# Sublayer 3 of a decoder: attention with decay, its probabilities computed key by key

## The chip, the cores and the metric

The kernel runs on one core of a Trainium2 chip. A core has a matrix engine (TensorE, written PE for its products and PEld for its weight loads), a vector engine (VectorE, DVE), a scalar engine (ScalarE, ACT) and GpSimd (POOL); SyncE (SP) issues transfers. SBUF is the core's working memory with 128 partitions, PSUM the eight banks of 128 x 512 f32 into which TensorE writes. The metric is the device time of one execution in microseconds, lower is better.

## The reference

A decoder of twelve sublayers in turn updates x (4 sequences of 512 tokens, 256 columns) by x + f(layernorm(x)). Sublayer 3 (counted from 0) is attention with 16 heads of 16 columns. Its keys and values come from a latent of 64 columns, and its scores are scaled by a decay that falls with the distance between query and key:

```python
q = x @ W_q;  k = x @ W_k;  v = x @ W_v
latent_kv = (k + v) @ W_down_kv                 # 64 columns
k_rec = heads(latent_kv @ W_up_k);  v_rec = heads(latent_kv @ W_up_v)
scores = einsum('bhqd,bhkd->bhqk', heads(q), k_rec) / sqrt(d)
decay = exp(-0.01 * abs(t[:, None] - t[None, :]))
attn = softmax(scores * decay, axis=-1)
out = einsum('bhqk,bhkd->bhqd', attn, v_rec)    # heads side by side again
return out @ W_o
```

So every score is multiplied by its decay before the maximum of its row is known, and that maximum is taken over the multiplied scores.

## The kernel before

Each engine has an instruction list of its own, written out in the program's text; semaphores order the engines against each other. Every sublayer is a set of such lists (`pe`, `act`, `dve`, `pool`), and they follow one another. No scheduler reorders anything: what stands first in an engine's list is done first. Sublayer 3 is the only user of the function `attention`; sublayers 4, 6, 7 and 9 use `turned_attention`.

**Sublayer 3, `attention`.** One pass treats one sequence: 64 units, each a head h and a block t of 128 queries. For a unit TensorE makes the scores of 128 queries against 512 keys in one PSUM bank (L362; weights `att_qs`, moving `ks`, three banks in rotation). VectorE multiplies them by the decay and takes the row maximum in one custom instruction, which writes to SBUF (L516, `att_sd`), followed by a read of its accumulator; then it negates the maximum (L519). ScalarE computes the exponentials into `att_p` with that as bias (L445). The values' product needs the keys on the partitions, so TensorE turns the tile by four 128x128 products with an identity (L375), six units later; ScalarE (L454) or VectorE (L532) in turn copies the turned tile out of PSUM to `att_pt`; and TensorE multiplies it with the values, a head's 16 columns and a column of ones for the sum (L386), eight units behind the score. At the end of a pass the result is turned back (L409), divided by the sums (L481, L484), turned (L414), copied (L470, L488), multiplied with W_o (L419), and added to x (L550).

Queries and keys are kept as a high and a low part. For each pair of heads a row block is built in PSUM by products with selection matrices (`sel`, L297 to L305) and copied to `att_qs` and `ks`. In the unit loop stand also the jobs of the next sequence: turning its normalised x, k + v (`s0`, `s1`), the latent, q and k (`JOBS`, through one bank). The four passes are a loop of three and a last one without such jobs.

**Sublayers 4, 6, 7 and 9, `turned_attention`.** Here scores are made twice for a pair of units. First the natural product, queries on the partitions (`maxima_pair`, L779), of which only the row maxima are kept (L971, one reduction over both banks of a pair). Four heads' maxima form a quad; they are turned by TensorE (job `m`, L751), copied to a row (`turn_mrow`), and moved by DMAs on ScalarE's queue (L893) into one row of `turn_qs`, so that the second product, with the keys on the partitions (`turned_pair`, L804), has the maximum already subtracted. Its exponentials (L904, 128 x 1024 at once) go to `turn_pt` and are the moving operand of the values' product as they stand (L824); nothing of them is turned. The natural products run 24 units (LEAD, 12 pairs) ahead of the turned ones. Three pairs of banks rotate between both kinds, bank 6 holds values, and bank 7 serves all jobs one after another. Tables say behind which unit a job stands: `NEXT` and `START` for the preparation of the following sequence, `LAST` for the end of the sequence before, `MAXIMA` for the quads. The heads' rows are put into place by 13 DMAs for each half on SP's queue (L1097, L1099), and before a group of sublayers begins ScalarE's queue issues loads of constant rows (L848). `natural(b, i)` gives the unit whose natural product stands at step i.

## Time and profile before

| | |
|---|---|
| median of three timed runs | 4767.88 us (4746.19, 4767.88, 4768.93) |
| profiled execution | 4753.68 us |
| span of its trace | 4751.7 us |
| PE busy | 3795.7 us (80%) |
| DVE busy | 2614.2 us (55%) |
| ACT busy | 1938.6 us (41%) |
| POOL busy | 1065.5 us (22%) |
| sublayer 3 | from 1491 to 2169 us |
| PE, DVE, ACT busy in it | 625.51, 369.65, 308.47 us |
| granted clock in it | 0.95 |

The busy shares are over the whole kernel, which goes through twelve sublayers with different limits; for one sublayer the stretch has to be cut out, as in the last three lines. The granted clock is that of TensorE: 1.0 stands for 2.4 GHz, 0.5 for 1.2 GHz. A row of the timeline gives an instruction's start and length; instructions of one line that follow one another closely are merged into a row with a count. In the groups by line, the last column is the idle time of the engine ahead of these instructions and who ended it.

### The profile page before, as it was taken

To read this page: it belongs to the slowest core of one execution; us is meant where nothing else is said; L and a number is where in the kernel's file an instruction comes from. 1 tells how busy PE (TensorE), PEld (TensorE's weight loads), DVE (VectorE), ACT (ScalarE), POOL (GpSimd) and SP (SyncE) were. 2 spreads that over 40 slices of the span, in tenths; PEclk is the share of its full clock that TensorE was granted. 3 is DMA by queue.
4 is the path that set the end of the run, shared out by engine and by line. 5 is a ranking of instruction groups with operands and counts; after the bars stand their busy time and mean duration, and the time that the engine had idled before them with its cause. 6 is when DMAs were issued, how large, how long until landed. Compare 5 with 4: busy or idle time off the path is not lost.

```text
span 4751.7 us, 52012 instructions
## 1 busy us (share of the span) xinstructions
PE 3795.7 (80%) x16600; PEld 2030.4 (43%) x16600; DVE 2614.2 (55%) x4814; ACT 1938.6 (41%) x2994; POOL 1065.5 (22%) x1073
## 2 busy tenths in 40 slices
PE   6888888888655999996787894888887977877775
PEld 3444444445322444442234563554335644552224
DVE  5868788794332555565564323456653224536775
ACT  5758586682111544452443121444551113432220
POOL 5656566561000000002120231000001320012111
PEclk9989898899855999997887896899996987988896
DMA  2000000001000000003333114333324134310000
GB/s 86 1 1 0 1 0 0 0 0 51 16 0 15 1 0 0 0 1 49 48 47 124 46 46 100 42 42 46 50 28 148 45 77 64 42 29 18 9 0 18
DMA packets 85163, 153.46 MB, mean 32 GB/s; under 512 B 12188, under 2 KB 45964, under 8 KB 83916
## 3 DMA queue, kind: packets, MB, share of 16 engines
q1 hardware_dynamic: 72224, 125.24, 13.3%
q0 software_dynamic: 7488, 20.46, 1.4%
q10 hardware_dynamic: 5228, 5.10, 0.8%
q8 instruction: 102, 1.67, 0.2%
q14 instruction: 121, 0.99, 0.1%
HBM read 78.16 MB, written 16.52 MB: 20 GB/s over the span
## 4 chain that ended last, share of the span: by engine, by line
PE 57%; DVE 16%; issue 11%; DVEq 4%; DMA 4%; ACT 3%; SPq 1%; POOL 1%; POOLq 1%; ACTq 0%
PE ps L1972 6%; PE ps L1195 5%; PE ps L1205 4%; PE ps L824 4%; PE ps L1990 3%; PE ps L386 3%; PE ps L779 3%; PE ps L804 2%; DVE turn_negm L971 2%; PE ps L762 2%; DMA turn_qs<-turn_mrow 2%; DVEq L1341 1%; DVEq L1335 1%; DVE xn L74 1%; PE ps L742 1%
## 5 line engine op out<-in xcount | busy, mean ns | idle before, releaser
L971 DVE TENSOR_REDUCE turn_negm<-ps 128x2 f32<-128x1024 f32 (+3 forms) x512 | 516.4, 1019 | 290.7 <-PE ps L788 160.2
L904 ACT ACTIVATE turn_pt<-ps 128x1024 f32<-128x1024 f32 (+3 forms) x512 | 436.3, 866 | 491.3 <-PE ps L813 225.2
L93 POOL TENSOR_TENSOR vareps<-mv,epsilon 128x4 f32<-128x4 f32 x56 | 12.0, 214 | 1536.1 <-DVE mv L66 1535.0
L1205 PE MATMUL ps<-dist_wt,dist_vp 128*128 128x512 f32 x512 | 275.3, 691 | 84.0 <-DVE ctx_seq L1345 84.0
L779 PE MATMUL ps<-turn_ks,turn_qs 64*128 64x512 f32 (+3 forms) x1024 | 249.2, 483 | 85.8 <-DMA turn_qs<-zeros 44.4
L804 PE MATMUL ps<-turn_qs,turn_ks 64*128 64x512 f32 (+3 forms) x1024 | 222.8, 435 | 100.4 <-DMA turn_qs<-turn_mrow 52.4
L1972 PE MATMUL ps<-mix_wgu,mix_xt 128*128 x624 | 299.1, 603 | 1.9 <-DVE mix_xt L2172 1.9
L1195 PE MATMUL ps<-dist_qa,dist_ka 128*128 128x512 f32 x512 | 282.0, 684 | 14.6 <-DVE dist_x L1322 14.1
L445 ACT ACTIVATE att_p<-att_sd,att_negm 128x512 f32<-128x512 f32 x256 | 185.1, 723 | 235.9 <-DVE att_negm L519 235.2
L386 PE MATMUL ps<-att_pt,att_vp 128*32 128x512 f32 x512 | 266.2, 604 | 0.0
L516 DVE CUSTOM_DVE_ANT_0 att_sd<-ps,decay 128x512 f32<-128x512 f32 x256 | 176.3, 689 | 143.5 <-PE ps L362 141.5
L824 PE MATMUL ps<-turn_pt,turn_vp 128*32 128x512 f32 (+3 forms) x2048 | 250.7, 564 | 3.6 <-ACT turn_pt L904 2.0
L1322 DVE TENSOR_SCALAR dist_x<-ps,dist_k 128x512 f32<-128x512 f32 x256 | 190.2, 750 | 96.8 <-PE ps L1195 81.6
L779 PEld LDWEIGHTS ps<-turn_ks,turn_qs 64*128 64x128 f32 x1024 | 106.5, 204 | 274.5 <-issue 172.8
L1329 DVE RECIPROCAL dist_wt<-dist_x 128x512 f32<-128x512 f32 x64 | 214.2, 3347 | 1.5 <-PE ps L1205 0.6
L1205 PEld LDWEIGHTS ps<-dist_wt,dist_vp 128*128 128x128 f32 x512 | 110.1, 224 | 214.4 <-issue 212.3
L1398 POOL TENSOR_TENSOR dist_x<-dist_x,dist_wt 128x512 f32<-128x512 f32 x128 | 165.9, 1296 | 47.6 <-ACT dist_wt L1271 39.3
L1402 POOL TENSOR_TENSOR dist_wt<-dist_x,dist_wt 128x512 f32<-128x512 f32 x128 | 169.9, 1328 | 20.7 <-issue 2.7
L1257 ACT ACTIVATE dist_x<-dist_x 128x512 f32<-128x512 f32 x256 | 144.6, 620 | 72.5 <-DVE dist_x L1322 71.9
L804 PEld LDWEIGHTS ps<-turn_qs,turn_ks 64*128 64x128 f32 x1024 | 104.6, 202 | 157.2 <-DVE turn_negm L971 77.1
L2185 DVE COPY mix_out<-ps 128x256 f32<-128x256 f32 x78 | 33.1, 424 | 242.6 <-PE ps L1990 242.6
L1260 ACT ACTIVATE dist_x<-dist_x,eps 128x512 f32<-128x512 f32 x256 | 163.8, 710 | 4.4
(509 smaller groups left out, 7584.3 us busy)
## 6 DMA issues: line engine op xcount, KB each, us to landing
turn_qs<-ks SPq DMA_DIRECT2D x192, 128.0 KB
turn_ks<-turn_k_hi SPq DMA_DIRECT2D x128, 128.0 KB
mix_wgu<-in_gu SPq DMA_DIRECT2D x32, 512.0 KB, 10.0
...
```

Of the source, the lines that this page charges most:

```text
L386: nc.tensor.matmul(e.ps[BLK * j:BLK * (j + 1), PVB[g % 2], lo:S], a.vp[:, c, h, :], a.pt[:, c, lo:S], start=(c == 0), stop=(c == T - 1), s ...
L445: nc.scalar.activation(a.p[:, h % 3, t, 0:width(t)], src, ACT.Exp, bias=a.negm[:, h % 2, t:t + 1])\
L779: last = nc.tensor.matmul(e.ps[:, banks[s], 0:width(b, t)], a.qs[r, at_slot, place_of_g, j // 2, t * P:(t + 1) * P], a.ks[r, at_slot, plac ...
L804: last = nc.tensor.matmul(e.ps[:, banks[s], first(b, c):S], a.ks[r, at_slot, place_of_g, j // 2, c * P:(c + 1) * P], a.qs[r, at_slot, plac ...
L824: last = nc.tensor.matmul(e.ps[BLK * j:BLK * (j + 1), VALUE, first(b, c):S], a.vp[:, b % 2, c, GROUP * g + j, :], a.pt[:, (b * CHUNKS + k) ...
L904: nc.scalar.activation(a.pt[:, (b * CHUNKS + k) % PT, j:j + 2, first(b, c):S], e.ps[:, banks:banks + 2, first(b, c):S], ACT.Exp, scale=cfg ...
L971: nc.vector.tensor_reduce(a.negm[:, g % 2, t, j // 2:j // 2 + 3:2], e.ps[:, banks:banks + 2, 0:width(b, t)], AX, ALU.max, negate=True)\
L1195: nc.tensor.matmul(e.ps[:, RING[i % 2], :], m.ka[:, h % 2, c * P:(c + 1) * P], m.qa[:, h % 2, :], start=True, stop=True).then_inc(m.d_psum ...
L1205: nc.tensor.matmul(e.ps[:, NUM[h % 2], :], m.vp[:, h % VBUFS, c, :], m.wt[:, h % 3, c, :], start=(c == 0), stop=(c == C - 1)).then_inc(m.p ...
L1322: nc.vector.tensor_scalar(m.x[:, h % 3, c, :], e.ps[:, RING[i % 2], :], m.k2[:, h % 2, c:c + 1], 0.0, ALU.add, ALU.max)\
L1329: nc.vector.reciprocal(m.wt[:, h % 3, 0, :], m.x[:, h % 3, 0, :]).then_inc(m.w_dve.sem, 1)
L1972: last = nc.tensor.matmul(e.ps[:, (GATE, UP)[h][j % 2], :], m.xt[:, j % 2, k, :], m.wgu[:, bass.ds(expert[j], 1), k, h * F:(h + 1) * F].re ...
```

## The change

`attention` goes, with all its buffers (`att_*`), its semaphores and the selection matrices `sel` (their load into `stage` and GpSimd's copy of them too). Sublayer 3 becomes a group of its own in `turned_attention`, with two flags, `decay` and `latent`. What `turned_attention` does for that group:

- `maximum`: for each of a pair's two banks VectorE multiplies the natural scores by the decay and takes the maximum, in one custom instruction as before, but it writes the product back into the bank that it reads (after: L574); it is two instructions a pair where the other sublayers have one reduction.
- `scale`: after the turned product VectorE multiplies both of its banks, 128 x 1024, by the decay in place (after: L585). The decay is symmetric, so its blocks by key are those by query.
- `subtract_maxima`: TensorE then adds the negative maxima to both banks, by a product of four rows: `turn_mrow` (the four heads' maxima of a quad, as ScalarE copied them with a factor of -1) against `turn_which`, which has ones in one of its four rows (after: L395). It stands one pair behind: at step i the natural product of a later unit comes first, then the subtraction for the pair before, then the turned product of this pair (`pair_before`). The exponentials wait for it (`whole_psum`) and stand one pair later too.
- The maxima of a quad are not moved by DMA in this group; the two DMAs per quad and the wait for them are not issued.
- Jobs `s0`, `s1` (k + v) and `l0` (the latent) stand behind units 12, 16 and 18; k comes from the latent by one product over 64 rows, and values by one product a block.
- q's and k's heads are put into place by DMAs on SP's queue like those of the other groups, where selection products did it. The context load of sublayer 4 stands on SP's queue behind those.

TensorE's list in the middle of a pass, before: one unit's score, the turning of a tile six units earlier and the values of one eight units earlier (`att_p` are probabilities, `consts` the identity, `att_pt` the turned tile).

```order
L361 REGISTER_ALU
L362 MATMUL ps<-ks,att_qs 128x512 [waits att_p_ready]
L373 REGISTER_ALU [waits att_p_ready]
L375 MATMUL ps<-consts,att_p 128x128 [waits att_pt_act]
L375 MATMUL ps<-consts,att_p 128x128 x3
L386 MATMUL ps<-att_pt,att_vp 32x512 [waits att_pt_act]
```

And after, the same place: what stands there for a pair of units (the natural product of two units, the subtraction for the pair before, the turned product, and a chunk of values, which comes behind every second pair).

```order
L351 MATMUL ps<-turn_ks,turn_qs 128x512 [waits turn_s_used]
L351 MATMUL ps<-turn_ks,turn_qs 128x512
L395 MATMUL ps<-turn_mrow,turn_which 128x512 [waits turn_scaled]
L395 MATMUL ps<-turn_mrow,turn_which 128x512
L376 MATMUL ps<-turn_qs,turn_ks 128x512 [waits turn_n_used]
L376 MATMUL ps<-turn_qs,turn_ks 128x512
L407 MATMUL ps<-turn_pt,turn_vp 32x512 [waits turn_s_used]
L407 MATMUL ps<-turn_pt,turn_vp 32x512 x3
```

The four turning products of each unit are gone, and the second score product and the four-row product have come in; the four-row product waits for VectorE's scaling (`turn_scaled`).

VectorE's list in the middle of a pass, before (one unit; the copy at the end is of a turned tile, for every second unit).

```order
L87 REGISTER_ALU
L516 ISA att_sd,att_mx<-ps,decay 128x512 [waits att_s_ready]
L516 ISA att_mx 128x1
L519 TENSOR_SCALAR att_negm<-att_mx 128x1
L532 COPY att_pt<-ps 128x512 [waits att_pv_done,att_pt_psum]
```

And after, for a pair of units.

```order
L574 ISA ps,turn_negm<-ps,decay 128x512 [waits turn_n_psum]
L574 ISA turn_negm 128x1
L574 ISA ps,turn_negm<-ps,decay 128x512
L574 ISA turn_negm 128x1
L585 TENSOR_TENSOR ps<-ps,decay 128x1024 [waits turn_s_psum]
```

The negation and the copy of turned tiles have left VectorE's list, and the scaling of 128 x 1024 has come in behind the two custom instructions.

The diff, cut to `turned_attention` and the set-up (the whole of `attention` is taken out):

```diff
+    if latent:
+        NEXT |= {12: "s0", 16: "s1", 18: "l0"}
+        START |= {12: "s0", 16: "s1", 18: "l0"}
...
+    def pair_before(b, i):
+
+        at, i = (b, i - 2) if i else (b - 1, UNITS - 2)
+        return (at, i) if 0 <= at < NB else None
...
+                if latent:
+                    last = nc.tensor.matmul(job, a.wqk[0:64, 1, 0, m * P:(m + 1) * P], a.lat[:], start=True, stop=True)
...
+            elif kind == "s":
+                for n, wk in enumerate((w["k"], w["v"])):
+                    for k in range(K):
+                        last = nc.tensor.matmul(job, wk[:, k, m * P:(m + 1) * P], e.xnt[:, k, :], start=(n + k == 0), stop=(n + k == K))
+            elif kind == "l":
                 for k in range(K):
-                    last = nc.tensor.matmul(job, a.wqk[:, 1, k, m * P:(m + 1) * P], kv[:, k, :], start=(k == 0), stop=(k == K - 1))
+                    last = nc.tensor.matmul(job[0:64, :], w["down"][:, k, :], a.kvt[:, k, :], start=(k == 0), stop=(k == K - 1))
...
-            if i % 16 == 0:
-                pe.wait_ge(*a.m_moved.at(use * B + b, 32 * (g + 1)))
+            if i % 16 == 0 and not decay:
+                pe.wait_ge(*moved(b, 32 * (g + 1)))
...
+        def subtract_maxima(b, i):
+
+            g, u = i // 16, i % T // 2
+            if i % 16 == 0:
+                pe.wait_ge(*job_done(b, f"m{g}"))
+            pe.wait_ge(*a.scaled.at(b, i // 2 + 1))
+            for s in range(2):
+                last = nc.tensor.matmul(e.ps[:, turned_banks(b, i) + s, :], a.which[:, 2 * s + u, :], a.mrow[0:GROUP, g % 2, :],
+                                        start=False, stop=True, skip_group_check=True)
+            last.then_inc(a.whole_psum.sem, 1)
...
                 if unit := natural(b, i):
                     maxima_pair(*unit)
+                if decay and (pair := pair_before(b, i)):
+                    subtract_maxima(*pair)
                 if 0 <= b < NB:
                     turned_pair(b, i)
...
+        if decay:
+            nc.scalar.copy(a.which[:], e.ident[0:GROUP, 0:GROUP].rearrange("p (n o) -> p n o", o=1).to_broadcast([GROUP, GROUP, P]))
+            act.drain()
...
+            elif kind == "m" and decay:
+                act.wait_ge(*job_psum(b, name))
+                if b * QUADS + m >= 2:
+                    act.wait_ge(*a.whole_psum.at(0, 8 * (b * QUADS + m - 1)))
+                nc.scalar.activation(a.mrow[0:GROUP, m % 2, :], e.ps[0:GROUP, JOB, :], ACT.Copy, scale=-1.0).then_inc(a.job_done, 1)
...
-            act.wait_ge(*at(a.s_psum, b, i // 2 + 1))
+            act.wait_ge(*at(a.whole_psum if decay else a.s_psum, b, i // 2 + 1))
...
-                if 0 <= b < NB:
-                    weights(b, i)
+                if pair := pair_before(b, i) if decay else (b, i):
+                    if 0 <= b < NB or decay:
+                        weights(*pair)
...
+            if decay:
+                for s in range(2):
+                    col = j // 2 + 2 * s
+                    last = nc.vector.tensor_tensor_reduce(e.ps[:, banks + s, :], e.ps[:, banks + s, :], e.decay[:, t, :], 1.0, -3e38,
+                                                          ALU.mult, ALU.max, a.negm[:, g % 2, t, col:col + 1])
+                last.then_inc(a.n_used.sem, 1)
...
+        def scale(b, i):
+            c, banks = i % 16 // T, turned_banks(b, i)
+            pair = e.ps[:, banks:banks + 2, :]
+            v.wait_ge(*a.s_psum.at(use * B + b, i // 2 + 1))
+            nc.vector.tensor_tensor(pair, pair, e.decay[:, c:c + 1, :].to_broadcast([P, 2, S]), ALU.mult).then_inc(a.scaled.sem, 1)
...
                 if unit := natural(b, i):
                     maximum(*unit)
+                if decay and 0 <= b < NB:
+                    scale(b, i)
...
-GROUPS = {4: (4,), 6: (6, 7), 9: (9,)}
+GROUPS = {3: (3,), 4: (4,), 6: (6, 7), 9: (9,)}
...
-            3: dict(decay=True, latent=True, jobs=9),
+            3: dict(decay=True, latent=True),
...
-            sp.dma_start(stage[:], ins["consts"][:, n_plain:n_const]).then_inc(e.const_loaded, 16)
...
-            nc.gpsimd.tensor_copy(e.sel[:].rearrange("p a b c -> p (a b c)"), stage[:])
```

## Rows read from the trace of the kernel before

**Rows 1.** The page, its first line.

```profile
span 4751.7 us, 52012 instructions
```

**Rows 2.** Timeline, the ends of sublayers 2 and 3 (start, length, engine, line).

```profile
1489.73 1.29 DVE L1767 TENSOR_TENSOR x<-x,ps 128x512 f32<-128x512 f32 x2 [3.87 <-PE ps L1632]
...
2142.76 0.50 PE L362 MATMUL ps<-ks,att_qs 128*128 128x512 f32 x1
...
2144.60 0.50 PE L362 MATMUL ps<-ks,att_qs 128*128 128x512 f32 x1
...
2168.31 0.69 DVE L550 TENSOR_TENSOR x<-x,ps 128x512 f32<-128x512 f32 x1 [1.04 <-PE ps L419]
```

**Rows 3.** Stretches, one pass: us, PE, PEld, DVE, ACT, POOL, PEclk, DMA share, GB/s.

```profile
1693.00:1852.00 159.00, 149.73 (x550) 66.62 (x548) 90.31 (x260) 76.35 (x122) 1.21 (x2) 0.97 0.00 0
```

**Rows 4.** Groups by line, 1491 to 2169 us (busy, mean ns, idle before).

```profile
L375 PE MATMUL ps<-consts,att_p 128*128 128x128 f32 x1024 | 158.4, 278 | 1.3 <-ACT att_pt L454 1.1
...
L516 DVE CUSTOM_DVE_ANT_0 att_sd<-ps,decay 128x512 f32<-128x512 f32 x256 | 176.3, 689 | 143.5 <-PE ps L362 141.5 <-issue 0.4
```

**Rows 5.** Timeline of VectorE, one custom instruction and its accumulator's read.

```profile
1542.22 0.69 DVE L516 CUSTOM_DVE_ANT_0 att_sd<-ps,decay 128x512 f32<-128x512 f32 x1
1542.84 0.08 DVE L516 DVE_READ_ACCUMULATOR2_ANT att_mx<- 128x1 f32 x1
```

**Rows 6.** Groups by line and form, the whole span.

```profile
L971 DVE TENSOR_REDUCE turn_negm<-ps 128x2 f32<-128x1024 f32 x320 | 386.2, 1219 | 150.6 <-PE ps L779 126.2 <-PE ps L788 21.0
...
L1336 DVE SCALAR_TENSOR_TENSOR dist_wt<-dist_x,dist_wt 128x512 f32<-128x512 f32 x64 | 82.6, 1291 | 4.8
```

**Rows 7.** One line's instructions: shortest/mean/longest in ns, when.

```profile
L2478 DVE TENSOR_TENSOR x<-x,mlstm_hn x4: 1225/1226/1226, 4383.9 to 4647.3; 128x1024 f32 x3, 128x1024 f32<-128x1024 f32 x1
```

**Rows 8.** Timeline, sublayers 7 and 4.

```profile
3365.61 0.50 PE L779 MATMUL ps<-turn_ks,turn_qs 64*128 64x512 f32 x2
...
3365.95 0.40 PE L804 MATMUL ps<-turn_qs,turn_ks 64*128 64x512 f32 x2
...
3368.09 1.07 PE L824 MATMUL ps<-turn_pt,turn_vp 128*32 128x512 f32 x8
...
2535.93 0.51 PE L804 MATMUL ps<-turn_qs,turn_ks 64*128 64x512 f32 x2 [0.32 <-DVE turn_negm L971]
...
2536.53 1.02 ACT L904 ACTIVATE turn_pt<-ps 128x1024 f32<-128x1024 f32 x1 [0.86 <-PE ps L804]
```

**Rows 9.** Timeline, the beginnings of sublayers 3 and 4.

```profile
1498.25 0.59 ACT L226 COPY xnt<-ps 128x512 f32<-128x512 f32 x1 [14.87 <-PE ps L198]
...
1519.48 0.75 DVE L256 SCALAR_TENSOR_TENSOR att_k_lo<-ps,zeros,att_k_hi 128x512 fp32r<-128x512 f32 x1 [1.94 <-ACT att_k_hi L235]
...
2173.08 7.06 ACTq L848 DMA_DIRECT2D turn_ks<-zeros  x2
...
2199.89 1.93 SPq L1097 DMA_DIRECT2D turn_qs<-ks  x3
...
2217.33 1.65 PE L779 MATMUL ps<-turn_ks,turn_qs 64*128 64x512 f32 x6 [9.26 <-DMA turn_ks<-turn_padbias]
```

**Rows 10.** Timeline, the end of sublayer 4.

```profile
2546.35 5.67 ACT L904 ACTIVATE turn_pt<-ps 128x1024 f32<-128x1024 f32 x6
...
2571.95 0.69 DVE L960 TENSOR_TENSOR x<-x,ps 128x512 f32<-128x512 f32 x1 [3.88 <-PE ps L762]
```

**Rows 11.** Stretches of 2 us in sublayer 4, columns as in rows 3.

```profile
2222.00:2224.00 2.00, 1.37 (x4) 0.35 (x4) 2.00 (x3) 0.00 (x0) 0.00 (x0) 0.50 1.09 116
...
2252.00:2254.00 2.00, 1.34 (x10) 0.48 (x6) 2.00 (x6) 2.00 (x4) 0.00 (x0) 1.00 0.00 0
```

**Rows 12.** Timeline, jobs on TensorE.

```profile
1506.96 3.70 PE L202 MATMUL ps<-xnt,weights_odd 128*128 128x512 f32 x8 [0.79 <-DVE att_kvt L249]
...
3324.34 1.98 PE L742 MATMUL ps<-ctx_seq,turn_wqk 128*128 128x512 f32 x4
```

**Rows 13.** Timeline of GpSimd at the kernel's start.

```profile
12.75 1.89 POOL L3201 CAST sel<-stage 128x2048 fp32r<-128x2048 f32 x1
```

513 lines of the change are left out of this document (48 added, 465 removed).

## The prediction

> **What bounds the kernel now.** I first looked at the page's span [rows 1] to have a time to subtract from: 4751.7 us in a profiled execution of 4753.68 us, so 2 us lie outside the span. The median of the three timed runs is 4767.88 us, 14 us above that execution; the sum below is made against 4753.68. Only sublayer 3 changes, so the rest of the reading is of that stretch: it runs from the end of the last add of sublayer 2, 1489.73 + 1.29 = 1491.0 us, to the end of its own last add, 2168.31 + 0.69 = 2169.0 us [rows 2]: 678 us. With four equal passes, one per sequence, of some 158 us (633 together), 45 us are left for the preparation ahead of them.
>
> The view by stretches is next [rows 3]: in one pass TensorE is busy 149.7 of 159 us at a granted clock of 0.97, VectorE 90 and ScalarE 76. The timeline says the same from the other side [rows 2]: one score product starts 1.84 us after the one before, and 64 of these make 118 us of the pass; projections, stacking products and the end of the pass are the rest. The groups by line [rows 4] say why: each of the 256 tiles of probabilities is turned by four 128-column products (L375), then VectorE or ScalarE copies it out of PSUM. VectorE's own product with the decay costs 0.69 us a tile [rows 4], the read of its maximum 0.08 more [rows 5]. So TensorE bounds sublayer 3, and the turning is the part of its load that the change takes out.
>
> **The change part by part.** I use N for the score product by query (a pair of heads), M for its maximum, R for the product by key, C for the scaling by decay, F for the four-row product. A pass has 32 pairs.
>
> *VectorE, the main term.* M is two of the present custom instructions with their accumulator reads. The read starts 0.62 us after its instruction, not 0.69 [rows 5], so a half costs between 0.70 and 0.77 us, and M 1.4 to 1.55. C is a two-input product over 1024 columns: a reduce that reads 1024 columns of PSUM takes 1.219 us [rows 6], a two-input product over 1024 in SBUF 1.226 [rows 7]; I take 1.2. The sum is 2.6 to 2.75 us a pair; I take 2.75, so 88 us a pass. What no row shows is VectorE writing into the PSUM bank that it reads. Lower bound: no extra, since input and output are as many as in the rows named. Upper bound: twice the time per column, as in the one row in which a two-input product over 512 columns takes 1.291 us [rows 6]. I take no extra: the PSUM rows are nearer in kind; that slow row is SBUF work beside GpSimd.
>
> A rule of the Trainium skill bears on that choice (VectorE: DVE Perf Modes, "The perf-mode tier table"): a two-tensor product with any operand in PSUM runs in the lowest mode, one element a cycle. By it, C is 1024 cycles and a fixed part, as in the reduce of rows 6, and the upper bound falls away; no run here shows the in-place form.
>
> *TensorE.* At the full clock R starts 0.34 us after N, and the eight records of a value chunk take 1.07 [rows 8]; a chunk serves two pairs. The two products of F use the same rows of the array, so I count them one behind the other: 0.34 for the first (what a pair takes until the next may start) and 0.2 for the second. Per pair: 0.34 + 0.34 + 0.53 + 0.54 = 1.75 us, below VectorE's 2.75. The low end for F is 0.34 us (both side by side, as N does it), the high end 0.68.
>
> The skill has a rule against counting F as small (TensorE: Matmul & The Clock Gate, "Why this matters for your kernels"): a product over few rows takes as long as one over all 128. If F cost by its rows it would be nearly nothing and TensorE stood at 1.2 us; VectorE bounds either way. Here N, over 64 rows, has half the rows of an L362 product and no shorter a record (0.50 us each [rows 2, 8]).
>
> *The loop between them.* On TensorE R stands behind F of the pair before, and F waits for C. From the end of one C: 0.54 for F, 0.60 from the start of R to the next engine's start [rows 8], 0.1 for each wait: 1.3 us, which M (1.5) covers. The other loop: C ends, F (0.54 + 0.25), exp 1.02 [rows 8], N 0.60, M 1.5, C 1.2 and 0.3 for three waits: 5.4 us for two pairs, 2.7 a pair. It stands next to VectorE's 2.75, so every further ScalarE job in its way is felt.
>
> *Jobs.* VectorE's own jobs (normalisation, low halves, values, normalising, two adds) come to some 12 us a pass, by 0.69 and 0.75 us for the common forms [rows 9, 10]. While TensorE does a long job, N is late and VectorE stands: a job of k + v takes 3.70 us, twice a pass, where it took as long before, and each projection of q 1.98 [rows 12]. C covers 1.2 to 1.5 us of a job; two of 3.7 (one waits behind a normalising job), one of 1.9 and two of 1.98 leave some 15 us, and ScalarE's copies 3 more: 18. Ends: 12 if the rest of M covers them, 30 if all of TensorE's job time is added. A middle pass is 88 + 12 + 18 = 118 us. The first has no jobs of a pass before it, but begins at the low clock: 112. The last prepares no further one, and its last 12 pairs have no M and go at F, R and C's own loop, 2.5 us: 55 + 30 + 8 = 93. Together 112 + 118 + 118 + 93 = 441 us.
>
> *The beginning* gets longer. ScalarE first issues six row loads, which in sublayer 4 occupy its queue until 2173.08 + 7.06 = 2180.1 [rows 9], 11 us after that sublayer begins. So the first copy of x comes at 1502 instead of 1498.25; from there to the low half of k it is 22 us as before (1498.25 to 1519.48 + 0.75) [rows 9]; then 13 transfers on SP's queue: in sublayer 4 N starts 17.4 us behind the first of them [rows 9]. N then starts at 1502 + 22 + 17.4 = 1542. Twelve pairs of N and M run ahead, 12 x 1.55 = 19 us, and the first R stands at 1562.
>
> *The end* is sublayer 4's: its last exp ends at 2546.35 + 5.67 = 2552.0, its last add at 2572.6 [rows 10]; 20.6 us, and 2 for the last F and exp ahead of it: 22.6. Last add: 1562 + 441 + 23 = 2026 us, against 2169.0: 143 us saved.
>
> *Elsewhere.* GpSimd's copy of the selection matrices, 1.89 us ahead of the first sublayer [rows 13], and a load ahead of the first weights fall away: 2 to 3 us. Sublayers 4 to 9 keep their code. The context of sublayer 4 is now issued behind sublayer 3's stacking, but a whole pass ahead of its use, so I count nothing; were it late, that sublayer's start would slip by its load.
>
> Sum: 4753.7 - 143 - 3 = 4608 us. I put **4610 us**, 3.0% below that execution.
>
> **Rivals.**
>
> A. *Jobs and loops add up instead of hiding.* The 5.4 us loop at 2.9 to 3.0 a pair and jobs at 30 us make a pass 138: 65 to 75 us more, 4675 to 4685. For it: two loops stand within 0.1 us of VectorE's load. Against: TensorE has 1 us free per pair.
>
> B. *VectorE in place at two cycles a column.* M becomes 2 x (0.72 + 0.53) = 2.5 and C 2.3: 4.8 to 4.9 us a pair, 157 us a pass, 177 with jobs; passes of 165, 177, 177, 149 and 31 us of lead end at 1573 + 668 + 23 = 2264: 95 us later than now, **4846 us**, slower. It decides from about 4.0 us a pair on, where a pass is as long as now. For it: no row shows the form. Against: reading PSUM and SBUF together is at the plain rate in all rows.
>
> C. *TensorE stays at its low clock.* In sublayer 4 it stood at 0.50 with 1.37 of 2 us busy while maxima paced it, and at 1.00 with 1.34 of 2 once it had been filled [rows 11]; here it begins in that same way. At 1.2 GHz a pair is 0.68 + 0.68 + 1.0 + 0.9 = 3.3 us and jobs double: 157 us a pass, 4736 us, no change. Against: at 3.3 us it would be full all the time, which in sublayer 4 lifted the clock.
>
> D. *The change doesn't do what it says*, that is the exp still waits for something else: the row moves by DMA are gone in the code, and no wait replaces them but F's. I give it no chance of its own.
>
> **How the numbers follow.** Forecast 0.68, A 0.12, C 0.08, B 0.12. The forecast's own range: passes of 103 (2.6 us a pair, 8 us of exposed jobs) to 132 us give 4555 to 4670. The range for 8 in 10 takes in A and nearly reaches C: 4560 to 4735. About half a per cent, some 24 us, is what can be told from no change here. Faster: forecast and A, 0.80; same: C, 0.08; slower: B, 0.12.
>
> **What would show it.** In the profile after, the two custom instructions per pair at about 0.69 us and the scaling at 1.2 us show rival B wrong; VectorE busy over 85% of a middle pass of 110 to 125 us, its waits short, with TensorE's clock above 0.9, shows the main term right. Scaling at 2.2 us or more is B; a clock near 0.5 with TensorE full is C; VectorE at 75% with waits on N or R is A. A last add of sublayer 3 near 2023 us (the start moved by 3) is the forecast; after 2145 it is wrong.

## The result, and the profile after

The changed kernel takes 4683.87 us (median of four runs, 4671.55 to 4686.06), the kernel before 4760.73 us in the four runs beside it. The ratio is 0.984, 95% interval 0.9821 to 0.9859: 1.6% faster, where 3.0% was forecast. The profiled execution took 4686.06 us against 4753.68.

The page of the changed kernel, its span, TensorE's busy share and TensorE's two rows of the forty slices (each slice is 117 us, so sublayer 3 is slices 13 to 18):

```profile
span 4684.0 us, 48460 instructions
...
PE 3702.4 (79%) x16024; PEld 1957.1 (42%) x16024; DVE 2615.4 (56%) x4522; ACT 1808.2 (39%) x2707; POOL 1066.0 (23%) x1075
...
PE   6888788888755899966786985898878957977775
...
PEclk9989988899855667667896996889987986988886
```

The granted clock stands at 5 to 7 tenths there, while the same engine's busy row shows 8 to 9 tenths in slices 14 to 17, the passes. Before, this sublayer ran at 0.97 in a whole pass [rows 3].

The view by stretches of the changed kernel, sublayer 3 cut at the first product by key, at the first scaling of each pass, at the end of the last scaling and at the last add (us, then busy us of PE, PEld, DVE, ACT, POOL, granted clock, DMA share, GB/s):

```profile
1488.50:1556.30 67.80, 37.58 (x78) 15.06 (x78) 23.31 (x69) 6.87 (x11) 5.10 (x6) 0.60 0.65 87
1556.30:1687.30 131.00, 123.28 (x378) 44.75 (x378) 90.24 (x183) 42.06 (x48) 1.21 (x2) 0.64 0.19 25
1687.30:1815.00 127.70, 115.95 (x424) 45.35 (x424) 91.66 (x192) 44.42 (x52) 1.21 (x2) 0.79 0.21 25
1815.00:1944.70 129.70, 120.34 (x424) 47.10 (x424) 91.94 (x191) 44.29 (x52) 1.21 (x2) 0.75 0.23 29
1944.70:2060.50 115.80, 101.60 (x342) 37.23 (x342) 68.16 (x118) 37.27 (x41) 0.00 (x0) 0.63 0.00 0
2060.50:2085.00 24.50, 16.06 (x54) 8.93 (x50) 4.02 (x10) 2.78 (x4) 0.00 (x0) 0.56 0.00 0
```

A pass is 116 to 131 us instead of the 159 of [rows 3], and not the 93 to 118 forecast. VectorE is busy 72% of a middle pass (91.66 of 127.7), TensorE over 90%, at a clock of 0.75 to 0.79 (0.64 and 0.63 in the first pass and the last). So TensorE still bounds sublayer 3, with far less to do than before, because it does it at 1.2 GHz for most of the time: over the four passes the mean is 0.70.

The changed kernel's groups by line in sublayer 3 (busy us, mean ns, idle before), for the steps that the prediction priced:

```profile
L574 DVE CUSTOM_DVE_ANT_0 ps<-ps,decay 128x512 f32<-128x512 f32 x256 | 171.3, 714 | 89.3 <-PE ps L351 88.6 <-issue 0.5
L585 DVE TENSOR_TENSOR ps<-ps,decay 128x1024 f32<-128x1024 f32 x128 | 159.6, 1247 | 46.7 <-PE ps L376 46.7
...
L395 PE MATMUL ps<-turn_mrow,turn_which 4*128 4x512 f32 x256 | 120.8, 559 | 26.8 <-DVE ps L585 25.3
```

The scaling takes 1247 ns and the custom instruction 714, each writing into the PSUM bank that it reads: a two-operand product in place costs 2% more than the reduce of [rows 6] (1219) or the SBUF product of [rows 7] (1226). Both idle columns name TensorE's products, N (L351) and R (L376): VectorE waits for TensorE.

The changed kernel's timeline at each clock shows why. TensorE around 1667 us, at the low clock (start, length, engine, line):

```profile
1665.04 1.21 PE L395 MATMUL ps<-turn_mrow,turn_which 4*128 4x512 f32 x2
1666.19 0.79 PE L376 MATMUL ps<-turn_qs,turn_ks 64*128 64x512 f32 x2
1666.91 1.93 PE L407 MATMUL ps<-turn_pt,turn_vp 128*32 128x512 f32 x8
1668.77 0.79 PE L351 MATMUL ps<-turn_ks,turn_qs 64*128 64x512 f32 x2
1669.50 1.22 PE L395 MATMUL ps<-turn_mrow,turn_which 4*128 4x512 f32 x2
```

VectorE in the same pair:

```profile
1667.03 1.23 DVE L585 TENSOR_TENSOR ps<-ps,decay 128x1024 f32<-128x1024 f32 x1 [0.23 <-PE ps L376]
...
1669.61 0.70 DVE L574 CUSTOM_DVE_ANT_0 ps<-ps,decay 128x512 f32<-128x512 f32 x1 [1.35 <-PE ps L351]
...
1671.48 1.23 DVE L585 TENSOR_TENSOR ps<-ps,decay 128x1024 f32<-128x1024 f32 x1 [0.46 <-PE ps L376]
```

And TensorE around 1756 us, at the full clock:

```profile
1754.76 0.72 PE L395 MATMUL ps<-turn_mrow,turn_which 4*128 4x512 f32 x2
1755.40 0.50 PE L376 MATMUL ps<-turn_qs,turn_ks 64*128 64x512 f32 x2
1755.83 1.06 PE L407 MATMUL ps<-turn_pt,turn_vp 128*32 128x512 f32 x8
1756.83 0.50 PE L351 MATMUL ps<-turn_ks,turn_qs 64*128 64x512 f32 x2
1757.26 0.73 PE L395 MATMUL ps<-turn_mrow,turn_which 4*128 4x512 f32 x2
```

From F to the next F with a value chunk between them it is 4.46 us at the low clock (1665.04 to 1669.50) and 2.50 at the full one, on TensorE without a gap both times. At the low clock VectorE waits 1.35 us for N alone. At the full clock its own work is nearly as long as TensorE's pair: 2.43 us from one pair to the next, where nothing holds it up (in the run with F over 64 rows below, the two custom instructions start at 1715.84 and 1716.45 us, the scaling at 1717.10, the next pair's first at 1718.27).

The next pair at the low clock has no value chunk:

```profile
1672.77 1.22 PE L395 MATMUL ps<-turn_mrow,turn_which 4*128 4x512 f32 x2
1673.91 0.79 PE L376 MATMUL ps<-turn_qs,turn_ks 64*128 64x512 f32 x2
...
1674.75 1.23 DVE L585 TENSOR_TENSOR ps<-ps,decay 128x1024 f32<-128x1024 f32 x1 [0.68 <-PE ps L376]
```

From scaling to scaling it takes 3.27 us (1671.48 to 1674.75), and this is a loop through both engines: 1.23 for the scaling, 0.06 until F, 1.14 from F to R, 0.84 from R to the next scaling.

The 67.6 us between the two profiled executions are: 2.5 ahead of sublayer 3, 81.4 in it (678.0 to 596.6), and 16.3 given back behind it, 6.3 of them in sublayer 4 (403.6 to 409.9). The passes leave 63 us to explain: from the first product by key to the last scaling 504.2 us, where 441 were forecast.

### The profile page after: what moved, and what is told of

It reads as the page before. It is cut to its first block, busy times and chain, and to the rows that moved or that the text cites. A ratio compares the mean times of both kernels' runs of the same rounds, so it can differ in the third digit from the quotient of the medians.

```text
span 4684.0 us, 48460 instructions
## 1 busy us (share of the span) xinstructions
PE 3702.4 (79%) x16024; PEld 1957.1 (42%) x16024; DVE 2615.4 (56%) x4522; ACT 1808.2 (39%) x2707; POOL 1066.0 (23%) x1075
## 4 chain that ended last, share of the span: by engine, by line
PE 55%; DVE 18%; issue 10%; DMA 5%; DVEq 5%; ACT 3%; SPq 2%; POOL 1%; POOLq 1%; ACTq 1%
PE ps L1591 6%; PE ps L814 5%; PE ps L407 4%; PE ps L824 4%; PE ps L351 3%; PE ps L376 3%; PE ps L1609 3%; DVE turn_negm L578 2%; PE ps L334 2%; DMA turn_qs<-turn_mrow 2%; PE ps L296 2%; DVEq L954 1%; SPq L716 1%; DVEq L960 1%; PE ps L304 1%
## 5 line engine op out<-in xcount | busy, mean ns | idle before, releaser
L503 ACT ACTIVATE turn_pt<-ps 128x1024 f32<-128x1024 f32 (+3 forms) x640 | 567.5, 897 | 732.5 <-PE ps L395 234.8
L351 PE MATMUL ps<-turn_ks,turn_qs 64*128 64x512 f32 (+3 forms) x1280 | 336.4, 518 | 102.3 <-DMA turn_qs<-zeros 46.8
L376 PE MATMUL ps<-turn_qs,turn_ks 64*128 64x512 f32 (+3 forms) x1280 | 310.0, 483 | 100.7 <-DMA turn_qs<-turn_mrow 51.2
L407 PE MATMUL ps<-turn_pt,turn_vp 128*32 128x512 f32 (+3 forms) x2560 | 359.7, 639 | 4.7 <-ACT turn_pt L503 3.1
L93 POOL TENSOR_TENSOR vareps<-mv,epsilon 128x4 f32<-128x4 f32 x56 | 12.0, 214 | 1492.8 <-DVE mv L66 1491.6
L351 PEld LDWEIGHTS ps<-turn_ks,turn_qs 64*128 64x128 f32 x1280 | 139.4, 212 | 376.7 <-issue 237.1
L376 PEld LDWEIGHTS ps<-turn_qs,turn_ks 64*128 64x128 f32 x1280 | 136.8, 211 | 220.7 <-DVE turn_negm L578 76.1
L574 DVE CUSTOM_DVE_ANT_0 ps<-ps,decay 128x512 f32<-128x512 f32 x256 | 171.3, 714 | 89.3 <-PE ps L351 88.6
L585 DVE TENSOR_TENSOR ps<-ps,decay 128x1024 f32<-128x1024 f32 x128 | 159.6, 1247 | 46.7 <-PE ps L376 46.7
L814 PEld LDWEIGHTS ps<-dist_qa,dist_ka 128*128 128x128 f32 x512 | 96.8, 210 | 149.5 <-DVE dist_x L941 100.6
```

Of the source, the lines that this page charges most:

```text
L351: last = nc.tensor.matmul(e.ps[:, banks[s], 0:width(b, t)], a.qs[r, at_slot, place_of_g, j // 2, t * P:(t + 1) * P], a.ks[r, at_slot, plac ...
L376: last = nc.tensor.matmul(e.ps[:, banks[s], first(b, c):S], a.ks[r, at_slot, place_of_g, j // 2, c * P:(c + 1) * P], a.qs[r, at_slot, plac ...
L407: last = nc.tensor.matmul(e.ps[BLK * j:BLK * (j + 1), VALUE, first(b, c):S], a.vp[:, b % 2, c, GROUP * g + j, :], a.pt[:, (b * CHUNKS + k) ...
L503: nc.scalar.activation(a.pt[:, (b * CHUNKS + k) % PT, j:j + 2, first(b, c):S], e.ps[:, banks:banks + 2, first(b, c):S], ACT.Exp, scale=cfg ...
L574: last = nc.vector.tensor_tensor_reduce(e.ps[:, banks + s, :], e.ps[:, banks + s, :], e.decay[:, t, :], 1.0, -3e38, ALU.mult, ALU.max, a.n ...
L814: nc.tensor.matmul(e.ps[:, RING[i % 2], :], m.ka[:, h % 2, c * P:(c + 1) * P], m.qa[:, h % 2, :], start=True, stop=True).then_inc(m.d_psum ...
```

## The experiments

All are made from the changed kernel. The table gives sublayer 3 from the end of sublayer 2's last add to the end of its own, the granted clock and TensorE's busy share from the first product by key to the end of the passes (the end of the last scaling, or 25 us ahead of the last add, which is the same to 2 us), and the time of the whole kernel (the median of four runs for the changed kernel and for F over 128 rows alone, with the jobs moved and with W_k + W_v; one run for each of the others).

| kernel | sublayer 3, us | clock | PE busy | whole, us |
|---|---|---|---|---|
| changed kernel | 596.6 | 0.70 | 91% | 4683.87 |
| changed kernel, second trace | 603.2 | 0.68 | 92% | 4673.11 |
| F over 64 rows | 532.0 | 0.80 | 86% | 4614.11 |
| F over 128 rows | 511.8 | 0.93 | 86% | 4601.37 |
| no scaling | 517.8 | 0.79 | 97% | 4588.99 |
| no scaling, F over 128 rows | 446.7 | 0.98 | 95% | 4533.0 |
| one 128-row product added | 654.7 | 0.70 | 94% | 4738.04 |
| four 128-row products added | 658.0 | 0.90 | 94% | 4741.93 |
| no F | 457.3 | 0.86 | 76% | 4527.06 |
| F over 128 rows, one reduction | 504.5 | 0.93 | 88% | 4587.11 |
| F over 128 rows, jobs moved | 514.7 | 0.93 | 87% | 4598.87 |
| F over 128 rows, W_k + W_v | 511.5 | 0.91 | 86% | 4578.34 |

**F over 128 rows.** The main theory after the result: TensorE is full and yet not granted its full clock, because so many of its products use few rows of the array.

```diff
-            nc.scalar.copy(a.which[:], e.ident[0:GROUP, 0:GROUP] ... to_broadcast([GROUP, GROUP, P]))
+            nc.scalar.copy(a.which[:], e.ident[:, 0:GROUP] ... to_broadcast([P, GROUP, P]))
-                last = nc.tensor.matmul(..., a.which[:, 2 * s + u, :], a.mrow[0:GROUP, g % 2, :],
+                last = nc.tensor.matmul(..., a.which[:, 2 * s + u, :], a.mrow[:, g % 2, :],
-                nc.scalar.activation(a.mrow[0:GROUP, m % 2, :], e.ps[0:GROUP, JOB, :], ACT.Copy, scale=-1.0)
+                nc.scalar.activation(a.mrow[0:64, m % 2, :], e.ps[0:64, JOB, :], ACT.Copy, scale=-1.0)
+            nc.gpsimd.memset(a.mrow[64:P].bitcast(F32), 0.0)
```

> The changed kernel with one edit: the product that adds the negative maxima runs over all 128 rows (124 of them zero) in place of four, the same number of products over the same 512 columns. Theory 'rows' (TensorE, though full, is not granted its full clock in sublayer 3 because most of its products use few of the array's rows): the product's length per clock stays, the granted clock of the four passes rises from 0.70 to over 0.9, a pass goes from 128-130 to 110-118 us, and the whole to 4620-4645 us. Theory 'gaps' (the clock falls because VectorE leaves TensorE waiting at the full clock, whatever the rows): no difference, 4670-4690 us. Theory 'chain' (the round trip scaling, maxima, exponential, next score product sets the pace, and the clock only follows): no difference either, 4670-4690 us.

It took 4601.37 us (4598.66 to 4607.38), a ratio to the kernel before of 0.9677 (0.9661 to 0.9693): 82 us less than the changed kernel, by rows of zeros. The stretches of its four passes:

```profile
1554.60:1658.60 104.00, 91.20 (x378) 34.82 (x378) 88.36 (x183) 42.12 (x48) 1.22 (x2) 0.92 0.24 31
1658.60:1771.70 113.10, 99.44 (x424) 39.62 (x424) 90.82 (x193) 44.41 (x52) 1.21 (x2) 0.94 0.24 29
1771.70:1883.10 111.40, 97.90 (x424) 39.24 (x424) 90.61 (x193) 44.29 (x52) 1.21 (x2) 0.95 0.27 34
1883.10:1975.00 91.90, 74.52 (x342) 28.86 (x342) 67.23 (x120) 37.31 (x41) 0.00 (x0) 0.93 0.00 1
```

The clock is 0.92 to 0.95, TensorE's records are as many (424 in a middle pass in both), and the passes are what the forecast had for the full clock. The products themselves are no quicker. All instructions of the line of F, duration min/median/max in ns, in the changed kernel:

```profile
L395 PE MATMUL ps<-turn_mrow,turn_which x256: 382/499/791, 1558.8 to 2061.6; 4*128 4x512 f32 x128
```

and in this one:

```profile
L395 PE MATMUL ps<-turn_mrow,turn_which x256: 387/495/796, 1557.2 to 1975.4; 128*128 128x512 f32 x128
```

Minimum and maximum, the lengths at either clock, are equal to 5 ns. What changed is only how often the clock was full. "Gaps" and "chain" expected no difference and fall. (The edit also copies 64 rows where four hold the maxima, and clears the others; the run with one product added, below, has both and stays at 0.70.)

**No scaling, with four rows and with 128.** Without VectorE's scaling TensorE has no one to wait for.

```diff
-            pe.wait_ge(*a.scaled.at(b, i // 2 + 1))
-                if decay and 0 <= b < NB:
-                    scale(b, i)
```

> The changed kernel without the scaling by decay of the product by key: VectorE's 1.25 us a pair and the wait for it are left out (and the exponential's argument is multiplied by 0.001, so that it stays finite). VectorE then needs 1.4 us a pair. Theory 'rows': TensorE is full without gaps and still at the low clock for most of the time, 3.9 us a pair, passes of 115 to 130 us, 4640-4690 us in all. Theory 'gaps': TensorE is full, so its clock is at 1.0 nearly throughout, 1.8 us a pair and 25 us of jobs: passes of 80-85 us, 4490-4520 us. Theory 'chain': the round trip of two pairs falls from 6.0 to 4.6 us, passes of 95 us, 4550-4570 us, at any clock.

> Both edits: the maxima's product over 128 rows, and no scaling of the product by key (argument of the exponential times 0.001). Theory 'rows': now full and with 128 rows in a third of its time, TensorE is at the full clock, 1.8 us a pair and 25 us of jobs, passes of 80-85 us, 4490-4520 us, some 150 us below the run without this edit. Theories 'gaps' and 'chain': as without the 128 rows, within 10 us.

The stretch of the passes, columns as above, with four rows:

```profile
1554.80:1979.20 424.40, 410.72 (x1568) 158.60 (x1568) 194.99 (x554) 168.11 (x190) 3.62 (x6) 0.79 0.19 24
```

and with 128:

```profile
1557.20:1910.40 353.20, 337.24 (x1544) 138.10 (x1544) 194.32 (x554) 165.02 (x188) 3.63 (x6) 0.98 0.23 29
```

In the first, TensorE is busy 97% of the time and is granted 0.79; in the second 95% and 0.98. Being full by the profile is not what the clock goes by here: "gaps" expected 1.0 nearly throughout in the first. The Trainium skill (TensorE: Matmul & The Clock Gate, "What's actually happening") has the clock set by how busy the array has been recently. If busy is read as the profile's busy share, the first run would have stood at the full clock by that, and the measured 0.79 decides against this reading. Both times missed the expectation of "rows": the first was 4589 us in place of 4640 to 4690 (424 us for 128 pairs are 3.3 us a pair, and not 3.9), the second saved 56 us and not 150, and stood at 4533 in place of 4490 to 4520. No theory had the first time; "gaps" and "chain" had the second within 10 us of the first, and fall by the 56.

**F over 64 rows.** The dose between.

```diff
-                last = nc.tensor.matmul(..., a.which[:, 2 * s + u, :], a.mrow[0:GROUP, g % 2, :],
+                last = nc.tensor.matmul(..., a.which[:, 2 * s + u, :], a.mrow[0:64, g % 2, :],
```

> The changed kernel with the maxima's product over 64 rows (60 of them zero) in place of four; nothing else. Theory 'rows' (how many of the array's rows the products use decides whether TensorE is granted its full clock): between the four-row form (granted clock 0.70 over the four passes, sublayer 3 in 597 us) and the 128-row form (0.93, 512 us), near 0.8 and 540-570 us. A rival, 'all or nothing' (something else in the 128-row form, such as its weights, lifts the clock): as the four-row form, 590-600 us, or as the 128-row form.

The passes of that run:

```profile
1556.00:1994.60 438.60, 378.99 (x1569) 165.71 (x1570) 336.27 (x682) 167.73 (x190) 3.63 (x6) 0.80 0.19 24
```

0.80 between 0.70 and 0.93: not all or nothing. Sublayer 3, in 532 us, is a little under the range given, and here the clock is not the only difference. F's first product and R's first start together:

```profile
1715.00 0.50 PE L395 MATMUL ps<-turn_mrow,turn_which 64*128 64x512 f32 x1
1715.01 0.50 PE L376 MATMUL ps<-turn_qs,turn_ks 64*128 64x512 f32 x1
```

Over four rows (1754.76 and 1755.40 above) and over 128 (1718.10 and 1718.76 below) R starts 0.64 and 0.66 us behind F. So the time of this run is no clean middle point between the two forms; its clock is.

**A product over 128 rows added.** If more rows are what is wanted, adding them should do as well.

```diff
+            last = nc.tensor.matmul(e.ps[:, turned_banks(b, i), :], a.none[:], a.mrow[:, g % 2, :], start=False, stop=True, skip_group_check=True)
             last.then_inc(a.whole_psum.sem, 1)
```

> The changed kernel, its four-row products kept, with one more product behind each pair of them: over 128 rows, with weights that are all zero, 512 columns, added into the same bank. That is 0.21 us more of TensorE's work a pair at the full clock and 0.43 at the low one. Theory 'rows': the clock rises as with the 128-row form although TensorE has more to do: 0.85 to 0.95 over the passes, sublayer 3 in 515-550 us. Theory 'load' (TensorE's products simply cost what they cost, and the 128-row form was quicker for another reason): 0.43 us a pair on top at the low clock, 55 us more, sublayer 3 in 630-655 us.

```profile
1557.40:2118.60 561.20, 528.75 (x1697) 204.13 (x1697) 347.31 (x682) 168.09 (x190) 3.64 (x6) 0.70 0.15 18
```

The passes (the row above, from the first product by key to the last scaling) stay at 0.70 and cost 57 us more, as "load" had it: the theory "rows" in its plain form, more rows and more clock, is wrong. What it left standing was another reading of the same runs: it is the four-row products, in a good part of TensorE's time, that hold the clock down, and replacing them is not the same as adding others. Two runs test that: one takes them out, one dilutes them further.

**No F.**

```diff
-                if decay and (pair := pair_before(b, i)):
-                    subtract_maxima(*pair)
-            act.wait_ge(*at(a.whole_psum if decay else a.s_psum, b, i // 2 + 1))
+            act.wait_ge(*at(a.scaled if decay else a.s_psum, b, i // 2 + 1))
```

> The changed kernel without the four-row products: the maxima are not subtracted, the exponential waits for the scaling alone (its argument times 0.001 so that it stays finite). The run 'fill' (128-row products of zero weights added to the four-row ones) left the clock at 0.70, so a plain 'more rows, more clock' does not hold. Theory 'few-row share' (four-row products in a good part of TensorE's time keep the clock down, and what is added beside them does not help): without them the clock is as in the 128-row form, 0.9 or more, VectorE bounds at 2.5 us a pair, sublayer 3 in 490-515 us. Theory '128-row products lift it' (the long full products of the 128-row form are what lifts the clock; without them TensorE has too little to do): clock 0.75 or less, 2.7-2.9 us a pair and jobs at the low clock, sublayer 3 in 540-580 us.

```profile
1554.40:1918.20 363.80, 278.18 (x1304) 106.16 (x1304) 326.25 (x680) 161.21 (x188) 3.62 (x6) 0.86 0.23 28
```

In its passes TensorE is busy 76% of the time, less than in any other run, and is granted 0.86, against 0.79 for the run that was busy 97% with four-row products in it. VectorE is busy 90% (326.25 of 363.8) and bounds. "128-row products lift it" expected 0.75 or less and falls. The clock is a little under the 0.9 expected, and sublayer 3, at 457.3 us, 33 us under its range: the round trip between two pairs and TensorE's way through the jobs lost F as well, which the expectation had left out; which of the two made the difference is not shown.

**Four products over 128 rows added.**

```diff
-            last = nc.tensor.matmul(e.ps[:, turned_banks(b, i), :], a.none[:], a.mrow[:, g % 2, :], start=False, stop=True, skip_group_check=True)
+            for s in (0, 1, 0, 1):
+                last = nc.tensor.matmul(e.ps[:, turned_banks(b, i) + s, :], a.none[:], a.mrow[:, g % 2, :], start=False, stop=True, skip_group_check=True)
```

> The changed kernel with four more products behind each pair of four-row ones, over 128 rows with zero weights, added into the two banks (the run 'fill' had one: clock 0.70, 4.4 us a pair). Theory 'few-row share': diluted to a fifth of TensorE's time, the four-row products no longer hold the clock down: 0.85 or more, 3.1-3.3 us a pair, sublayer 3 in 540-590 us, 65 to 115 us less than with one. Theory 'zero weights count for nothing': clock 0.7 or less, 5.2 to 5.6 us a pair, sublayer 3 in 760-900 us.

```profile
1558.20:2122.70 564.50, 529.99 (x2080) 238.91 (x2081) 348.47 (x682) 168.07 (x190) 3.63 (x6) 0.90 0.15 18
```

The clock rose to 0.90 in the passes, so products of zero weights do count, and diluting the four-row products works on the clock. On the time the expectation missed: three more products a pair came at next to no cost (564.5 us against 561.2 with one) but saved nothing. The four stand between F and R:

```profile
1667.91 1.18 PE L398 MATMUL ps<-turn_mrow,turn_none 128*128 128x512 f32 x4
1669.02 0.50 PE L376 MATMUL ps<-turn_qs,turn_ks 64*128 64x512 f32 x2
```

They put 1.11 us into the loop from scaling over F and R to the next scaling, so that it takes 3.6 us at the full clock, and a pair with a value chunk fills TensorE for as long.

**One reduction for the maxima.** In the 128-row form, is VectorE the bound, as the forecast had it?

```diff
-                    last = nc.vector.tensor_tensor_reduce(e.ps[:, banks + s, :], e.ps[:, banks + s, :], e.decay[:, t, :], 1.0, -3e38, ...)
+            nc.vector.tensor_reduce(a.negm[:, g % 2, t, j // 2:j // 2 + 3:2], e.ps[:, banks:banks + 2, 0:width(b, t)], AX, ALU.max, negate=not decay)
```

> The 128-row form, and the maximum taken in one reduction over the pair's 1024 raw scores (1.22 us) in place of two products with the decay (1.42 us); the decay is left out of the maxima (and the exponential's argument is multiplied by 0.001 so that it stays finite). Theory 'VectorE bounds at the full clock': 0.2 us less a pair that has no job beside it, sublayer 3 shorter by 15 to 26 us than the 128-row form's 512. Theory 'the round trip of two pairs bounds': half of it, or as much through the trip (the maximum stands in it): 10 to 26 us. Theory 'TensorE bounds': 0 to 5 us.

Its groups by line, VectorE in the passes:

```profile
L578 DVE TENSOR_TENSOR ps<-ps,decay 128x1024 f32<-128x1024 f32 x127 | 155.8, 1227 | 27.3 <-PE ps L376 22.5
L571 DVE TENSOR_REDUCE turn_negm<-ps 128x2 f32<-128x1024 f32 x116 | 141.3, 1218 | 45.9 <-PE ps L351 45.5
```

Sublayer 3 became 7.3 us shorter, which lies in none of the ranges (0 to 5, 10 to 26 and 15 to 26 us). The 0.2 us a pair were overstated: the two custom instructions with their reads start 0.65 us apart in the lead, 1.30 us a pair, and not 1.42; and the pairs with no job beside them fell from 2.50 to 2.49 us only. The timeline of such a pair shows what holds them:

```profile
1716.81 1.23 DVE L578 TENSOR_TENSOR ps<-ps,decay 128x1024 f32<-128x1024 f32 x1
...
1718.10 0.73 PE L395 MATMUL ps<-turn_mrow,turn_which 128*128 128x512 f32 x2 [0.15 <-DVE ps L578]
1718.76 0.50 PE L376 MATMUL ps<-turn_qs,turn_ks 64*128 64x512 f32 x2
...
1719.30 1.23 DVE L578 TENSOR_TENSOR ps<-ps,decay 128x1024 f32<-128x1024 f32 x1
```

From scaling to scaling it is 2.49 us: 1.23, then 0.06 until F, 0.66 from F to R and 0.54 from R to the next scaling. This loop of one pair stands as high as VectorE's own load in the 128-row form (2.43 us), so lightening VectorE gains almost nothing in such a pair. It was in none of the three theories.

**The jobs moved.** In the 128-row form the steps with the jobs s0 and s1 take 9.1 and 7.4 us instead of 2.5.

```diff
-        NEXT |= {12: "s0", 16: "s1", 18: "l0"}
+        NEXT = {4: "x0", 8: "x1", 18: "s0", 20: "s1", 22: "l0", 24: "q0", 28: "k0", 40: "q1", 44: "k1", 48: "v0", 52: "v1"}
+        LAST = {6: "t0", 12: "t1", 14: "t2", 16: "t3", 30: "o0", 32: "o1", 34: "y0", 38: "y1"}
```

> The 128-row form with the jobs of the next sequence moved: s0, s1 and the latent behind units 18, 20 and 22 in place of 12, 16 and 18, where each stood behind a job that VectorE had still to read out (t1, t3), q0 and k0 behind 24 and 28, and the ends o0, o1, y0, y1 behind 30, 32, 34, 38. In the 128-row form the steps with s0 and s1 take 9.1 and 7.4 us in place of 2.5. Theory 'order of jobs' (s0 and s1 wait in TensorE's list for VectorE's reading of t1 and t3, and VectorE stands behind them): these steps take 5 to 6 us, 4 to 6 us saved in each of two passes and part of it in the others, 4585-4595 us. Theory 'length of jobs' (the 3.7 us of the product itself are what shows): nothing saved, 4598-4606 us.

It took 4598.87 us (4595.9 to 4610.55; ratio 0.9676, 0.9657 to 0.9695), the 128-row form's time. TensorE's timeline in the 128-row form:

```profile
1680.32 5.40 PE L308 MATMUL ps<-xnt,weights_odd 128*128 128x512 f32 x8 [1.60 <-DVE turn_on L553]
...
1692.77 3.70 PE L308 MATMUL ps<-xnt,weights_odd 128*128 128x512 f32 x8 [1.83 <-DVE turn_on L553]
```

and with the jobs moved:

```profile
1693.44 3.70 PE L309 MATMUL ps<-xnt,weights_odd 128*128 128x512 f32 x8
...
1698.60 3.70 PE L309 MATMUL ps<-xnt,weights_odd 128*128 128x512 f32 x8
```

The waits of 1.60 and 1.83 us behind VectorE are gone, as "order of jobs" had it, and the middle passes are 3.2 us shorter (109.8 and 108.3 for 113.0 and 111.4); the first pass and the last lost as much (2.7 and 4.0 us). The expectation of 4585 to 4595 was missed; the time is the one that "length of jobs" had (4598 to 4606), but not for its reason.

**W_k and W_v summed once.** Half the products in s0 and s1.

```diff
-                for n, wk in enumerate((w["k"], w["v"])):
-                    for k in range(K):
-                        last = nc.tensor.matmul(job, wk[:, k, m * P:(m + 1) * P], e.xnt[:, k, :], ...)
+                for k in range(K):
+                    last = nc.tensor.matmul(job, w["k"][:, k, m * P:(m + 1) * P], e.xnt[:, k, :], ...)
+                nc.gpsimd.tensor_tensor(w_of(b + 1)["k"][:], w_of(b + 1)["k"][:], w_of(b + 1)["v"][:], ALU.add)
```

> The 128-row form, with W_k + W_v summed once by GpSimd ahead of the first pass, so that the jobs s0 and s1 are two products over 256 rows each in place of four: 1.85 us in place of 3.70. Theory 'length of jobs' (VectorE's scaling covers 1.25 us of a job, the rest shows as it is): 1.85 us less in each of two jobs in three passes and 5 us in the preparation at the low clock, 14 to 17 us less than the 128-row form: 4584-4590 us. Theory 'clock' (these long jobs over 128 rows are what lifts the clock in each pass): the granted clock falls from 0.93 to 0.85 or less and the time is 4600-4630 us.

Its timeline, the same two jobs:

```profile
1681.74 3.68 PE L309 MATMUL ps<-xnt,weights_odd 128*128 128x512 f32 x4 [1.60 <-DVE turn_on L554]
...
1692.46 3.46 PE L309 MATMUL ps<-xnt,weights_odd 128*128 128x512 f32 x4 [1.84 <-DVE turn_on L554]
```

Four records take 3.68 and 3.46 us, where eight took 5.40 and 3.70. The s1 of the 128-row form took its 3.70 us at the full clock; four at nearly this length are at the low clock, to which TensorE fell around its wait of 1.6 and 1.8 us. Sublayer 3 takes 511.5 us, as the 128-row form's 511.8: its middle passes are 3.5 and 0.8 us shorter, its last pass and its end 2.1 and 2.7 us longer. So the 14 to 17 us of "length of jobs" did not come, and the clock of the passes, 0.91, is not the 0.85 of "clock". Of the kernels that leave nothing out it is the quickest, 4578.34 us (4571.53 to 4590.09; ratio 0.9632, 0.9610 to 0.9655), but the trace shows its gain elsewhere: sublayers 6 and 7 in 626.3 us against 640.0 and sublayer 4 in 402.8 against 409.7, whose code is the same. All four times of this kernel lie below all four of the 128-row form (4598.66 to 4607.38), so it is not one execution's luck; why those sublayers ran quicker is open. Moving the jobs and summing the weights together was not tried.

**Both kernels again.** For the 16 us lost behind sublayer 3.

> The kernel before once more, for a second trace. In the first pair of traces sublayers 4 to 11, whose code is the same, took 16 us longer after the change (sublayer 4 410 in place of 404 us, sublayer 9 333 in place of 324). Theory 'the change delays them' (sublayer 4 begins with TensorE at the low clock, and what is gained is partly given back): again 404 and 324 us here, and 410 and 333 in the second trace of the changed kernel. Theory 'scatter' (the clock in unchanged sublayers differs from one execution to the next): values between these for both kernels, and sublayers 6 and 7 anywhere from 626 to 643 us as in the experiments so far.

> The changed kernel once more, for a second trace. Sublayer 3: 597 us again within 5 us, granted clock 0.70 over its passes. Theory 'the change delays them': sublayers 4 and 9 at 410 and 333 us again. Theory 'scatter': either of them nearer to 404 and 324 us.

The kernel before repeated itself: sublayer 4 in 403.7 us, 9 in 323.0, 6 and 7 in 637.5 (403.6, 323.6 and 638.2 in the first trace). The changed kernel took 410.2, 324.6 and 627.2 (409.9, 333.5 and 640.2). So some 6 us in sublayer 4 belong to the change: in ten of the twelve traces without the old `attention` it takes 409.4 to 410.2 us (406.7 without the scaling, 402.8 with W_k + W_v). Sublayer 9 took 324.6 to 334.1 us in these twelve, each time more than before; how much of that is the change and how much scatter stays open. Sublayer 3 of the changed kernel took 603.2 us, 1 us outside the range given. The 6 us begin in the sublayer's preparation. Stretches from its first wide projections to its first product by query, before:

```profile
2193.00:2217.30 24.30, 11.16 (x30) 4.93 (x30) 2.90 (x6) 1.17 (x2) 7.49 (x8) 0.85 0.71 84
```

and after:

```profile
2109.00:2135.60 26.60, 13.53 (x33) 5.65 (x31) 2.90 (x6) 1.17 (x2) 7.50 (x8) 0.76 0.65 77
```

TensorE reaches its full clock later there, and 2.3 us are lost at once: the first product by query comes 50.4 to 50.8 us into the sublayer in all twelve traces, and 48.3 in both of before. Before, TensorE came from a sublayer run at 0.97, now from one that ends at 0.56; but that is not enough to explain it, as F over 128 rows without the scaling ran its passes at 0.98 and its last 25 us at 0.80, and its sublayer 4 begins as late (50.5 us) and takes 409.4 us. The reason stays open.

## Why the prediction was right or wrong

The direction and the range held: 4683.87 us lies in 4560 to 4735. The size did not: 4610 was 74 us too low, and in the profiled execution's own sum, 4607.7 against 4686.06, 78 us are missing. They are 63 in the passes, 16 behind sublayer 3, 2 at its end and the start's 3 the other way. That the time lies in the range is in part luck: the upper part of the range was there for rival A, and what filled it is the low clock of rival C, which had a chance of 0.08. By the prediction's own signs the main term failed: VectorE was busy 72% of a middle pass and not over 85%, and the clock was 0.75 to 0.79 there and not above 0.9.

- **VectorE, the main term: right in kind, a little too dear.** A scaling costs 1.247 us (1.2 forecast), a custom instruction 0.714. The reads overlap more than thought: VectorE's own work is 2.43 us a pair, and a pair with no job beside it comes every 2.50 us at the full clock, for 2.75. Rival B, in place at two cycles a column, is refuted by the same rows. The Trainium skill's rule (VectorE: DVE Perf Modes, "The perf-mode tier table") that an operand in PSUM means the lowest mode for a two-tensor product agrees: 1.247 us for 1024 columns, where [rows 7] have 1.226 in SBUF.
- **TensorE: the step that failed.** Its sum of 1.75 us a pair took the full clock for granted. At the full clock N, F, R and half a value chunk start 0.43, 0.64, 0.43 and 0.5 us apart, 2.0 in all (F was 0.1 too cheap, N and R 0.09 each), which VectorE would still have covered. But the clock was 0.70. A pair took 4.46 us with a value chunk, by TensorE's products alone, and 3.3 without one, 3.9 on average, and VectorE waited. The argument against rival C ("at 3.3 us it would be full all the time, which in sublayer 4 lifted the clock") was wrong: in sublayer 4 there are no four-row products. With F over 128 rows, and the lists otherwise the same, the clock was 0.93 and the passes took 420 us, below the 441 forecast.
- **The loop between them.** From the end of one scaling over F and R to the next, 1.3 us were forecast, and at the full clock it is 0.06 + 0.66 + 0.54 = 1.26. But the maxima, priced at 1.5 to cover it, take 1.26 too, so the loop stands level with VectorE and is not covered with room to spare. At the low clock it is 0.06 + 1.14 + 0.84 = 2.04, and it alone makes the pair without a chunk 3.27 us.
- **The rule on few rows.** Taken from the Trainium skill (TensorE: Matmul & The Clock Gate, "Why this matters for your kernels"), it was weighed for the length of F, and there the trace agrees: 382 ns at the least and 791 at the most over four rows, 387 and 796 over 128. What the rows did to the clock no view of the kernel before could well show, since its only products of so few rows are 16 of 8 rows and 8 columns in a later sublayer; rival C's chance of 0.08 was too small for an operation without a row.
- **Rival C, its price.** 157 us a pass and 4736 us went too far the other way, although its 3.3 us a pair at the low clock was too little for the 3.9 measured: TensorE was at the full clock for part of each pass, as from 1734 to 1785 us in the second, behind the job s1 and in the units after it, with the four-row products among them. 128 us for a middle pass lies between C and the forecast. The time that rival A gave, 4675 to 4685, and its sign, VectorE at some 75% with waits on N and R, were met, but not by A's mechanism: A had middle passes of 138 us without the low clock, and at a clock of 0.94 and 0.95, with F over 128 rows, they take 113 and 111.
- **Jobs.** 30 us a middle pass were forecast, and in the 128-row form they are 113.0 - 32 x 2.50 = 33 and 31 us.
- **The beginning and the end.** N was forecast for 1542 us, 1539.5 with the earlier start, and came at 1539.62. The first R came at 1556.30 for 1559.5, as the twelve pairs ran ahead at 1.30 us and not 1.55 (and as the 1562 written for 1542 + 19 was 1 too many). From the last scaling to the last add it is 24.6 us, for 22.6.
- **Elsewhere.** The 2 to 3 us ahead of the first sublayer are not shown: sublayer 3 began 2.5 us earlier in the first pair of traces, but at 1488.9 us in the second trace of the kernel before, and anywhere from 1486.5 to 1492.8 in the twelve traces without the load. Counting nothing for the sublayers behind missed about 6 us in sublayer 4.
